# Inverse row sums widened on GpSimd and spread by two transposes in a fused attention and feed-forward kernel

## The diff under test

GpSimd writes each of the four reciprocals of a query 64 times side by side into `inverse` (128 x 256, which now serves twice: as source of the transposes and, after ScalarE's copy, as multiplier). TensorE turns it with two 128x128 transposes where it had four matmuls with a broadcast operand. The wait for the pair before moves from TensorE to GpSimd. Besides, TensorE's `f1` 4 goes ahead of `v` 2, and VectorE's `sums_inverse` of pair 1 goes earlier.

```diff
--- before.py
+++ after.py
@@ -205,6 +205,7 @@
             max_ready = sem("max_ready")
             exp_done = sem("exp_done")
             rinv_ready = sem("rinv_ready")
+            inverse_cols = sem("inverse_cols")
             inverse_psum = sem("inverse_psum")
             inverse_rows = sem("inverse_rows")
             p_hi = sem("p_hi")
@@ -260,7 +261,7 @@
 
 
         USES = [
-            ("f1", 3, 3, 1, sig.u_ready, 8, 4), ("v", 2, 1, 2, sig.v_lo, 4, 3), ("f1", 4, 3, 0, sig.u_ready, 8, 5),
+            ("f1", 3, 3, 1, sig.u_ready, 8, 4), ("f1", 4, 3, 0, sig.u_ready, 8, 5), ("v", 2, 1, 2, sig.v_lo, 4, 3),
             ("q", 1, 1, 1, sig.q_ready, 2, 2), ("ctxT", 1, 0, 2, sig.zT_ready, 8, 4), ("v", 3, 1, 0, sig.v_lo, 4, 4),
             ("f1", 5, 3, 2, sig.u_ready, 8, 6), ("f2", 0, 4, 1, sig.out_ready, 2, 1), ("xT", 0, 0, 2, sig.zT_ready, 8, 6),
             ("xT", 1, 0, 0, sig.zT_ready, 8, 8), ("f1", 6, 3, 2, sig.u_ready, 8, 7), ("v", 0, 0, 1, sig.v_lo, 4, 1),
@@ -485,15 +486,9 @@
                 mm.then_inc(sig.sim_psum, 1)
 
             def spread_inverse(b, k, pair):
-                if at(b, 0) and pair == 0:
-                    pe.wait_ge(sig.wmean_ready, 2)
-                pe.wait_ge(sig.rinv_ready, PAIRS * b + pair + 1)
-                if due(PAIRS * b + pair):
-                    pe.wait_ge(sig.o_scaled, PAIRS * b + pair)
+                pe.wait_ge(sig.inverse_cols, PAIRS * b + pair + 1)
                 for qt in range(TT):
-                    for h in range(2):
-                        mm = nc.tensor.matmul(pv_ps[DH * h:DH * h + DH, S + qt * P:S + (qt + 1) * P],
-                                              rinv[:, pair % 2, qt, h:h + 1].broadcast_to([P, DH]), identf[:, :], start=True, stop=True)
+                    mm = nc.tensor.transpose(pv_ps[:, S + qt * P:S + (qt + 1) * P], inverse[:, qt * P:(qt + 1) * P], identf[:, :])
                 mm.then_inc(sig.inverse_psum, 1)
 
             def pv(b, k, pair):
@@ -610,10 +605,10 @@
                     sim(*b, 1)
                 if c:
                     spread_inverse(*c, 3)
+                if d:
+                    f1(*d, 4)
                 if b:
                     v(*b, 2)
-                if d:
-                    f1(*d, 4)
                 if c:
                     pv(*c, 3)
                 if b:
@@ -1038,6 +1033,8 @@
 
             def sums_inverse(b, k, pair):
                 dve.wait_ge(sig.exp_done, 2 * (UNITS * b + 2 * pair + 2))
+                if due(PAIRS * b + pair - 1):
+                    dve.wait_ge(sig.inverse_cols, PAIRS * b + pair - 1)
                 nc.vector.reciprocal(rinv[:, pair % 2, :, :], psums[:, pair % 2, :, :]).then_inc(sig.rinv_ready, 1)
 
             def out_scaled(b, k, pair):
@@ -1192,6 +1189,7 @@
                     kv_lo(*a, 1)
                 if b:
                     scores_max(*b, 4)
+                    sums_inverse(*b, 1)
                     probs_lo(*b, 3)
                 if d:
                     product(*d, 6)
@@ -1212,8 +1210,6 @@
                     product(*d, 7)
                 if a:
                     kv_lo(*a, 3)
-                if b:
-                    sums_inverse(*b, 1)
                 if d:
                     taps(*d, 6)
                 if c:
@@ -1325,6 +1321,15 @@
 
                 deviation(b, xmv, xve, xrs, xng, xnb, 1.0 + EPS, EPS * EPS, sig.x_moments, sig.x_vareps, sig.x_rstd, sig.x_negated, sig.x_shift)
 
+            def inverse_wide(b, k, pair):
+                pool.wait_ge(sig.rinv_ready, PAIRS * b + pair + 1)
+                if due(PAIRS * b + pair):
+                    pool.wait_ge(sig.o_scaled, PAIRS * b + pair)
+                pool.sem_inc(sig.passed, 1)
+                nc.gpsimd.tensor_scalar(inverse[:, :].rearrange("p (g o) -> p g o", o=DH),
+                                        rinv[:, pair % 2, :, :].rearrange("p t h -> p (t h)").rearrange("p (g o) -> p g o", o=1).broadcast_to([P, 2 * TT, DH]),
+                                        1.0, 0.0, ALU.mult, ALU.add).then_inc(sig.inverse_cols, 1)
+
             def hidden_scaled(b, k, i):
                 if at(b, B - 1) and i >= 2:
                     return
@@ -1334,18 +1339,25 @@
                     .then_inc(sig.h_scaled, 1)
 
             def iteration(t, par):
-                n, a, c, d, e = (batch(t, par, lag) for lag in (-1, 0, 2, 3, 4))
+                n, a, b, c, d, e = (batch(t, par, lag) for lag in (-1, 0, 1, 2, 3, 4))
                 if e:
                     hidden_scaled(*e, 1)
                     hidden_scaled(*e, 2)
+                if c:
+                    inverse_wide(*c, 3)
                 if a:
                     x_deviation(*a)
                 if e:
                     hidden_scaled(*e, 3)
+                if b:
+                    inverse_wide(*b, 0)
+                    inverse_wide(*b, 1)
                 if c:
                     x1_deviation(*c)
                 if n:
                     ctx_deviation(*n)
+                if b:
+                    inverse_wide(*b, 2)
                 if d:
                     hidden_scaled(*d, 0)
```

## The computation

```python
sim = jnp.einsum('bhid,bhjd->bhij', q, k)
sim = sim - jax.lax.stop_gradient(jnp.max(sim, axis=-1, keepdims=True))
attn = jax.nn.softmax(sim, axis=-1)
out = jnp.einsum('bhij,bhjd->bhid', attn, v)
...
x = x + jnp.tanh(g_xattn[0]) * _L0_xattn_ref(ctx_1024, _layernorm(x, axis=-1), ...)
x = x + jnp.tanh(g_ffn[0]) * _L0_ffn_ref(_layernorm(x, axis=-1), ...)
```

## Baseline

| | before |
|---|---|
| median of 3 runs | 2313.43 us (2312.48 to 2316.78) |
| the profiled execution's own time, and its span | 2314.7 us, 2312.9 us |
| TensorE matmul busy | 2151.6 us (93%) |
| VectorE busy | 2103.1 us (91%) |
| ScalarE busy | 1778.2 us (77%) |
| GpSimd busy | 478.0 us (21%) |
| mean granted clock of TensorE | 0.974 |
| chain that ended last | PE 84%, DVE 9%, issue 4%, DMA 2%, ACT 1%; PE pv_ps L495 3% |
| busy in the 70 us from 1133 to 1203 us | PE 67.42, DVE 68.31, ACT 58.43, POOL 18.09 us |

### One profiled run, no edit

The page is one execution under the profiler, slowest core; times in us unless marked ns, Lnnn a source line. Parts: engine busy times, 40 slices in busy tenths (PEclk is TensorE's granted clock), DMA queues, the critical chain, the costliest instruction groups (busy, mean ns, idle before and its releaser), DMA issues.

```text
span 2312.9 us, 44244 instructions
## 1 busy us (share of the span) xinstructions
PE 2151.6 (93%) x14347; PEld 1200.8 (52%) x14408; DVE 2103.1 (91%) x3437; ACT 1778.2 (77%) x3306; POOL 478.0 (21%) x528
## 2 busy tenths in 40 slices
PE   3899999999999999999999999999999999999864
PEld 2455555555555555555555555555555555555432
DVE  3588999998989899898989999898998989999987
ACT  4748888887878788787878878787887878888642
POOL 1320222220222221122221122222012222211122
PEclk9999999999999999999999999999999999999977
DMA  6335444344454444454434545444454543433320
GB/s 228 101 83 106 110 90 107 84 101 97 97 116 87 86 104 96 89 114 96 102 79 100 111 89 114 84 104 89 97 101 102 112 87 91 102 96 87 78 69 19
DMA packets 612595, 225.76 MB, mean 98 GB/s; under 512 B 575456, under 2 KB 575456, under 8 KB 611808
## 3 DMA queue, kind: packets, MB, share of 16 engines
q1 hardware_dynamic: 609712, 214.00, 42.0%
q10 hardware_dynamic: 2608, 8.39, 0.9%
HBM read 62.96 MB, written 16.78 MB: 34 GB/s over the span
## 4 chain that ended last, share of the span: by engine, by line
PE 84%; DVE 9%; issue 4%; DMA 2%; ACT 1%; SPq 0%; DVEq 0%
PE gen L426 15%; PE gen L427 14%; PE gen L428 14%; PE sim_ps L484 10%; PE gen L602 9%; PE gen L594 8%; PE pv_ps L509 7%; PE pv_ps L495 3%; PE gen L519 2%; DVE probs L1036 1%; DVE late L1099 1%; DVE late L1114 1%; DMA late<-in_L_ffn_w 1%; DVE wT L999 1%; DVE amaxc L1127 1%
## 5 line engine op out<-in xcount | busy, mean ns | idle before, releaser
L1333 POOL TENSOR_TENSOR late<-late,sc 128x1024 f32<-128x1024 f32 x126 | 310.5, 2487 | 472.3 <-ACT sc L821 472.3
L729 ACT ACTIVATE sim_ps<-sim_ps,nmax 128x512 f32<-128x512 f32 x512 | 337.2, 659 | 29.7 <-DVE nmax L1031 27.6
L810 ACT ACTIVATE late<-late,cb,cw 128x256 f32<-128x256 f32 x512 | 277.1, 591 | 106.4 <-DVE late L1099 49.0
L1031 DVE TENSOR_REDUCE nmax<-sim_ps 128x2 f32<-128x1024 f32 x256 | 308.8, 1206 | 47.7 <-issue 29.8
L1036 DVE SCALAR_TENSOR_TENSOR probs<-sim_ps,probs 128x1024 f16<-128x1024 f32 x256 | 310.1, 1211 | 7.8 <-ACT probs L736 7.8
L594 PE MATMUL gen<-xqT,wT 128*128 128x256 bf16 x2048 | 264.7, 276 | 43.6 <-issue 39.3
L484 PE MATMUL sim_ps<-k,q 64*128 64x512 f32 x1024 | 298.1, 660 | 3.8 <-DVE probs L1036 2.5
L736 ACT ACTIVATE probs<-sim_ps 128x1024 f16<-128x1024 f32 x256 | 262.1, 1024 | 8.1
L1305 POOL TENSOR_SCALAR nve<-nmv 128x2 f32<-128x2 f32 x32 | 6.2, 193 | 1222.2 <-DVE nmv L1014 1222.2
L594 PEld LDWEIGHTS gen<-xqT,wT 128*128 128x128 bf16 x2048 | 200.9, 99 | 99.8 <-issue 50.1
L602 PE MATMUL gen<-wT,late 128*128 128x512 bf16 x963 | 222.7, 385 | 19.3 <-DVE late L1099 8.3
(11 more groups left out here) (126 smaller groups left out, 4024.4 us busy)
## 6 DMA issues: line engine op xcount, KB each, us to landing
cin<-in_ctx SPq DMA_DIRECT2D x32, 512.0 KB, 3.9
xin<-in_x SPq DMA_DIRECT2D x32, 512.0 KB, 4.6
late<-in_x SPq DMA_DIRECT2D x32, 512.0 KB, 4.6
out<-late SPq DMA_DIRECT2D x64, 256.0 KB, 2.7
late<-in_L_ffn_w ACTq DMA_DIRECT2D x1, 4096.0 KB, 22.8
pT<-probs SPq DMA_TRANSPOSE x256, 3.9
wT<-in_L_xattn_Wkv SPq DMA_DIRECT2D x1, 2048.0 KB, 12.3
late<-in_L_ffn_w ACTq DMA_DIRECT2D x1, 2048.0 KB, 8.6
```

Source lines behind the costliest of these rows:

```text
L729: nc.scalar.activation(sim_ps[:, s % 2, h, :], sim_ps[:, s % 2, h, :], ACT.Exp, bias=nmax[:, s % 2, h:h + 1], accum_out=psums[:, s // 2 % ...
L810: nc.scalar.activation(y[:, c, :], u[:, j % 4, c % 2, 1:S + 1], ACT.Identity, bias=cb[:, c:c + 1], scale=cw[:, c, 1:2]) \
L1031: nc.vector.tensor_reduce(nmax[:, s % 2, :], sim_ps[:, s % 2, :, :], AX.X, ALU.max, negate=True).then_inc(sig.max_ready, 1)
L1333: nc.gpsimd.tensor_tensor(part, part, sc2[:, :].rearrange("p (o n) -> p o n", o=1).broadcast_to([P, 4, S]), ALU.mult) \
```

## Timing with the edit

Change in run time: +0.39%.

The changed kernel takes 2323.13 us (median of 7 runs, 2321.80 to 2325.21), the kernel before on the same chips 2315.71 us (7 runs, 2312.48 to 2317.31). The ratio is 1.0039 with a 95% interval of 1.0029 to 1.0049: the change makes the kernel about 8 us slower. The profiled execution has a span of 2321.3 us at a mean granted clock of 0.963, against 2312.9 us and 0.974 before.

The account below looks back on a forecast made before the run. TensorE was taken to bound the kernel in steady state, VectorE close behind. Forecast: 2313 - 41 - 2 + 10 + 6 + 14 = 2300 us, with 2284 to 2317 us holding it 8 times in 10.

Parts of the forecast that it names:

- TensorE is the limit, and the spread's 128 x 0.32 = 41 us are saved on it.: Steady state: each of 128 spreads falls from 0.59 us to 0.27 on TensorE, the busiest engine, saving 41 us directly.
- The way through GpSimd costs 0.6 us in every second iteration, 10 us in all.: Pair 3 in every second iteration: GpSimd pass with hand-over adds 0.6 us to the inverse's path, 16 x 0.6 = 10 us.
- VectorE follows a faster TensorE with another 6 us lost.: Steady state: VectorE, busy 68.3 of 70 us, has little slack to follow a faster TensorE; 6 us taken for it.
- The loop's turn: Behind the loop's turn, where the clock is low: a few us more saved, beyond the 41 us.
- TensorE stands until 125 us at the start and loses 14 us once.: Iteration 1, batch 0, pair 2: GpSimd's copy queues behind weight rounding; TensorE stands until about 125 us, losing 14 us once.
- The way to the other side: VectorE is the real limit.: Steady state: TensorE's saving turns into waits for VectorE, some 10 us remain against the start's 14, kernel ends at 2317 us.

## Review

### Why the prediction was wrong

Forecast were 2300 us and a gain; measured were 2323.13 us, outside the range of 2284 to 2317 us, against 2315.71 before.

The main cause: the change works on TensorE, where it saves more than was forecast, but it puts passes into GpSimd's queue, in order, and what these delay costs more than TensorE saves. One stands behind the rounding of the weights, and TensorE is idle for 16.4 us; with that one pass moved the kernel took 2307.58 us instead of 2323.13. One shifts GpSimd's multiplication of the hidden layer onto VectorE's taps (its passes of the convolution), a pair of which then takes 2.42 us instead of 0.87; with GpSimd's small operations moved ahead of that pass the kernel took 2305.88 us. With both moved it took 2287.50 us, 1.1% less than the kernel before. A third loss stayed in all of these: at each turn of the loop TensorE is idle for 4.4 us instead of 3.6 and then runs longer at its lower clock.

Step by step:

- *TensorE is the limit, and the spread's 128 x 0.32 = 41 us are saved on it.* (The spread is TensorE's part of widening and turning the reciprocals.) Right in kind, too small in size. A batch's four spreads cost 2.57 us before, from start to start (0.59, 0.81, 0.58, 0.59), and 0.98 us after (0.27, 0.22, 0.22, 0.27). That is 1.59 us a batch, or 51 us; the cheaper of the old spreads had been taken for all. TensorE's busy time fell by 27 us only, since more of its work runs at the low clock, behind the turns and behind the stand at the start (mean granted clock 0.963, from 0.974).
- *The way through GpSimd costs 0.6 us in every second iteration, 10 us in all.* Right: the wait at pair 3 went from 0.42 to 1.04 us. Where nothing else disturbs, the two terms close: 1.59 - 0.62 = 0.97 us, and with GpSimd's order mended an iteration inside a turn takes 64.80 us instead of 65.81, 1.01 less.
- *VectorE follows a faster TensorE with another 6 us lost.* This step failed. The prediction priced GpSimd's pass by its own length and never asked what moves behind it on the same engine, nor what VectorE does at that time. Iterations inside a turn gained 0.26 us and not 1.01. The 0.75 us between are the held taps, since the reorder on GpSimd alone gave them back; over these 11 iterations and the four ahead of the loop that is 11 us, where 6 were set. Putting the four matmuls back while GpSimd's passes stayed did not bring back the old time (2324.33 us), so the kernel loses time without the transposes and without TensorE's new waits. Most of that loss lay at the loop's turns; inside them VectorE had slack beside the slower TensorE, and an iteration lost only 0.18 us.
- *The loop's turn was not in the sum.* It was taken as fixed. TensorE's gap there grew from 3.57 to 4.43 us, with a longer stretch at the low clock, and the iterations with a turn, which should have gained the spreads' 1.59 us, became 0.30 us longer. Eleven times 1.89 is 21 us, the largest loss of all. With GpSimd's passes and VectorE's wait for them added to the kernel before, matmuls and order kept, the gap is 4.36 us and the kernel took 2325.12 us (ratio 1.0049); with the changed order alone 3.82 us and 2315.70 us (ratio 1.0006). So the longer gap comes with the passes or with that wait. Which of the two and how, is open (see the last section). It isn't the whole of the low clock either: in the 10 us from the start of the gap the granted clock is 0.83 on average before, 0.67 in the changed kernel and 0.77 with the passes alone.
- *TensorE stands until 125 us at the start and loses 14 us once.* Right in kind, 2 us too small: it stood until 125.5 us, 16.4 us idle, and the first batch's maxima came 16 us later.
- *The way to the other side: VectorE is the real limit.* Near to what happened: the chain of waits of the changed kernel is 33% VectorE (9% before). But VectorE was not the limit by its list. It was made so by the held passes; with them gone the chain is 82% TensorE.
- *The last batches* had no term but their share of the 41 us. The last five gained 7.0 us. Not all of it is the transposes' work: with GpSimd's passes alone, and the old matmuls, they gained 4.1. In the kernel before, a pair of taps there took 2.96 us, from 2150.5 us, beside the same multiplication on GpSimd, and with the passes it misses it. So part of this gain looks like the same collision with the other sign, and is luck; no run tries it alone.

Worked out from these rows, as an estimate: 51 us saved, 10 lost on the way through GpSimd, 16 at the start, 11 by the held taps and 21 at the turns make the kernel 7 us slower, and the spans differ by 8.4.

The hold is what the Trainium skill describes in "SBUF — State Buffer", section "SBUF: two separate sides": a VectorE operation with two SBUF inputs and a GpSimd operation that reads SBUF share a port pair under an exclusive lock, and whichever starts first keeps it for its whole instruction. This trace agrees with that rule: the multiplication started at 1153.24, the first tap could have run from 1153.85, and the pair ended 0.68 us behind the multiplication's end at 1155.59. The table of VectorE and GpSimd operations by their times would have shown it before the run: the taps start 0.73 us behind that multiplication's end, and the change delays it by more. (Before, it started 0.17 us ahead of the reciprocal of pair 3; in the changed kernel it starts 2.32 us behind it.)

### What to carry to other kernels

A pass given to an idle engine that works in order is paid three times: by its length, by what it waits for (everything queued behind it waits too), and by what the shifted work behind it then meets on other engines. So write down, for the engine that gets the pass, what stands behind the new wait and who runs then, at the start of the program as well as in steady state. And when an operation that nobody changed gets longer in the second profile, look for the other engine that runs at that moment: here moving four small operations by two microseconds was worth twice the loss that the change had shown.

### What the runs showed of the hardware

- A pair of VectorE passes with two SBUF operands each takes 0.87 us, and 2.42 us if a GpSimd multiplication of two SBUF operands is under way. Passes that read PSUM did not stretch beside it: in the kernel before, reductions of 1.19 and 1.21 us and a product of 0.68 us ran during that multiplication, as long as elsewhere. The single-input pass to 16 bit (`TENSOR_SCALAR late<-late`, 128x1024) took 0.68 us alone, and in most cases 1.1 to 1.5 us, at most 2.5, while GpSimd was multiplying.
- Two 128x128 transposes of 32-bit data cost TensorE 0.22 to 0.27 us at the full clock, four matmuls 64 columns wide with the identity as moving operand 0.59 us, and 0.81 us at one of the four places of a batch; at the low clock 0.48 and 1.05 us.
- The turn of a hardware loop cost TensorE 3.6 us of idle time, and 4.4 us (4.35 to 4.43) in each of the six kernels in which GpSimd has more instructions in the loop and VectorE one more wait for each pair, even where TensorE's instructions are those of before. The queues' table of the page counts two more packets on one of the two instruction queues in these kernels (140 instead of 138). In each of the 11 gaps of the six kernels two packets start on that queue, and one in each gap of the kernel before and of the one with the order alone. Of one gap, before and then in the changed kernel:

```profile
q8 instruction: 1, 0.02, 1.9%
q14 instruction: 1, 0.01, 0.5%
```

```profile
q8 instruction: 1, 0.02, 1.4%
q14 instruction: 2, 0.02, 0.9%
```

The Trainium skill, "Runtime: NRT & Kernel Launch", section "Instruction fetch mechanics", has it that a taken branch out of the loaded pages forces a fetch of its target by DMA before execution goes on. That the gap of one engine follows the code of another through such fetches fits these counts, but no run here shows it.
